# Two-layer AdaLN transformer kernel: bias split moved ahead in the setup, attention scores regrouped where no maxima are left, last statistics interleaved with the last additions

**Trace summary.** How to read it: one execution, slowest core, us unless ns; L and a number is a source line. 1 busy time by engine, 2 the same in 40 slices (tenths; PEclk the granted TensorE clock), 3 DMA queues, 4 the chain that set the end, 5 groups by cost and what they waited for, 6 DMA issues and landing times. The chain is left out here.

```text
span 4228.0 us, 71082 instructions
## 1 busy us (share of the span) xinstructions
PE 3919.3 (93%) x25408; PEld 1561.6 (37%) x25408; DVE 3730.7 (88%) x6455; ACT 2852.3 (67%) x5527; POOL 460.2 (11%) x595
## 2 busy tenths in 40 slices
PE   7777669799999999999999999999999998499999
PEld 4444335422222223222223322222332222266666
DVE  7666875599999998999999999999899993699997
ACT  3444666538888886888887788888688887244443
POOL 1222004200000000000000000000000000233332
PEclk9888779979999999999999999999999999799999
DMA  3000004512212121212122112122112121000000
GB/s 121 0 0 0 0 8 159 176 33 56 58 51 63 53 59 44 59 51 63 53 59 57 46 51 65 50 60 58 45 51 64 52 59 28 21 16 17 16 17 18
DMA packets 268691, 206.98 MB, mean 49 GB/s; under 512 B 177344, under 2 KB 229318, under 8 KB 267337
## 3 DMA queue, kind: packets, MB, share of 16 engines
q1 hardware_dynamic: 268360, 202.71, 16.7%
HBM read 142.32 MB, written 59.24 MB: 48 GB/s over the span
## 5 line engine op out<-in xcount | busy, mean ns | idle before, releaser
L1267 DVE TENSOR_REDUCE a_pieces<-ps 128x1 f32<-128x512 f32 x4096 | 2542.7, 682 | 56.6 <-PE ps L1376 48.0
L1354 ACT ACTIVATE a_prob<-ps 128x512 f32<-128x512 f32 x4096 | 2117.3, 604 | 470.9 <-PE ps L1408 470.9
L1376 PE MATMUL ps<-a_ka,a_qa 48*128 48x512 bf16 x4096 | 1344.0, 387 | 22.5 <-DMA a_ka<-qk_parts 21.5
L1402 PE MATMUL ps<-a_qa,a_ka 48*128 48x512 bf16 x4096 | 1170.2, 380 | 14.1 <-ACT a_prob L1354 14.1
L1408 PE MATMUL ps<-a_qb,a_kb 50*128 50x512 bf16 x4096 | 1163.0, 378 | 3.6 <-DMA a_qb<-a_topT 3.6
L1425 PE MATMUL ps<-a_prob,a_vh 128*32 128x512 f32 x8192 | 1092.7, 605 | 0.7 <-ACT a_prob L1354 0.7
L1402 PEld LDWEIGHTS ps<-a_qa,a_ka 48*128 48x128 bf16 x4096 | 291.3, 94 | 986.9 <-ACT a_prob L1354 850.2
L1376 PEld LDWEIGHTS ps<-a_ka,a_qa 48*128 48x128 bf16 x4096 | 310.0, 94 | 366.5 <-DVE a_pieces L1267 240.2
L1408 PEld LDWEIGHTS ps<-a_qb,a_kb 50*128 50x128 bf16 x4096 | 292.5, 95 | 240.8 <-issue 5.1
L1804 PE MATMUL ps<-f_w_gu,f_xT 128*128 128x512 f32 (+1 forms) x768 | 325.9, 561 | 1.9 <-ACT f_xT L1602 1.8
L1316 POOL CAST a_top_hi<-a_top 128x16 bf16<-128x16 f32 x64 | 12.6, 196 | 2321.9 <-DVE a_top L1270 2321.9
(11 more groups left out here) (210 smaller groups left out, 3477.4 us busy)
## 6 DMA issues: line engine op xcount, KB each, us to landing
qk_parts<-p_parts SPq DMA_DIRECT2D x64, 384.0 KB, 2.8
a_qb<-qk_parts SPq DMA_DIRECT2D x128, 192.0 KB
a_kb<-qk_parts SPq DMA_DIRECT2D x384, 64.0 KB
a_qa<-qk_parts SPq DMA_DIRECT2D x128, 128.0 KB
a_ka<-qk_parts SPq DMA_DIRECT2D x128, 128.0 KB
o_rows<-a_o_raw SPq DMA_DIRECT2D x64, 256.0 KB, 13.1
x<-in_L_attn_x SPq DMA_DIRECT2D x4, 2048.0 KB, 14.8
v_rows<-p_v SPq DMA_DIRECT2D x16, 512.0 KB, 3.4
```

What stands on the lines that cost most here:

```text
L1267: step_read.done(dve.tensor_reduce(pieces[:, n % 2, index // GB, index % GB:index % GB + 1], bank, AX_X, ALU.max))
L1354: units_out.done(act.activation(prob[:, g % 2, q, :], ps[:, u % S_BANKS, :], ACT.Exp, scale=0.25))
L1376: ins = pe.matmul(bank, qa[rows, r, t * P:(t + 1) * P], ka[rows, r, key:key + GN], start=True, stop=True)
L1402: pe.matmul(to, ka[rows, r, keys], qa[rows, r, tokens], start=True, stop=False)
```

**Timings so far.**

| | us |
|---|---|
| time before, median of 3 runs (lowest, highest) | 4224.26 (4219.55, 4224.49) |
| profiled execution: own time / span | 4229.77 / 4228.0 |
| TensorE busy in the span | 3919.3 (93%) |
| VectorE busy | 3730.7 (88%) |
| ScalarE busy | 2852.3 (67%) |
| GpSimd busy | 460.2 (11%) |

**Task.**

```python
mod = (_silu(L0_c) @ L0_wmod).reshape(L0_c.shape[0], 6, 1, -1)      # the same for layer 1
h = _layernorm(x, axis=-1) * (1 + ca) + sa
x = x + ga * _L0_attn_ref(h, W_qk, b_qk, lepe_w, lepe_b)           # qk = x @ W_qk.T + b_qk; elu + 1; linear attention
h = _layernorm(x, axis=-1) * (1 + cb) + sb
x = x + gb * _L0_ffn_ref(h, ...)
...
def _L1_attn_ref(x, Wq, Wk, Wv, Wp, bp):
    ...
    attn = jnp.einsum('bhqd,bhkd->bhqk', q, k) * scale             # 4 x 16 heads, 2048 x 2048 each
    attn = jax.nn.softmax(attn, axis=-1)
    o = jnp.einsum('bhqk,bhkd->bhqd', attn, v)
    ...
    out = jnp.einsum('bgc,oc->bgo', o, Wp) + bp
```

**Change tried.** Three places are touched. In the setup, the small constants and weights of the first attention are loaded ahead of the second transfer of x, the identity matrix gets a semaphore of its own and is loaded later, and the bias split stands between the first two groups of statistics. In the attention, where a slot has no maxima, score 3 is made together with score 2, on rows 64, ahead of the weighing; the order of the units follows. At the end of the attention, the statistics of two tiles are taken right after the addition that completes them.

```diff
--- before.py
+++ after.py
@@ -267,7 +267,7 @@
         c_loaded, const_loaded, silu, spread, rows, gate_rows, copied, o_sem, var_ready, std_ready = (
             sem(n) for n in ("c_loaded", "const_loaded", "silu", "spread", "rows", "gate_rows", "copied", "order", "var_ready",
                              "std_ready"))
-        b2_zero = sem("b2_zero")
+        b2_zero, ident_loaded = sem("b2_zero"), sem("ident_loaded")
         w_loaded = [sem(f"w_loaded{layer}") for layer in range(LAYERS)]
         x_loaded = [sem(f"x_loaded{b}") for b in range(B)]
         CW = 3 * D // 2
@@ -289,12 +289,12 @@
 
             load_w(0)
             load_x(0)
+            sp.dma_start(core.part[:, :], d["part"]).then_inc(const_loaded, 16)
+            weights.load(sp, d, const_loaded)
             load_x(1)
             load_w(1)
-            sp.dma_start(core.ident[:, :], d["ident"]).then_inc(const_loaded, 16)
-            sp.dma_start(core.part[:, :], d["part"]).then_inc(const_loaded, 16)
-            weights.load(sp, d, const_loaded)
             load_x(2)
+            sp.dma_start(core.ident[:, :], d["ident"]).then_inc(ident_loaded, 16)
             load_x(3)
             next_weights.load(sp, d, b2_zero)
 
@@ -355,6 +355,8 @@
                 tile_stats(order, core, range(b * TB, (b + 1) * TB))
 
             stats(0)
+            dve.wait_ge(const_loaded, 16 * (1 + weights.LOADS))
+            weights.prepare(order, core)
             stats(1)
             dve.wait_ge(copied, ROWS)
             finish_modulation(order, mods[0], sign)
@@ -364,10 +366,9 @@
                 order(dve.tensor_scalar(core.scaleT[:, 0, c, :], core.ps[:, 4 + c, B:2 * B], 1.0, None, ALU.add))
                 order(dve.tensor_copy(core.scaleT[:, 1, c, :], core.ps[:, 4 + c, 2 * B:3 * B]))
             floor_gates(order, core.gateT[:, :, :], sT[:, :, :])
-            dve.wait_ge(const_loaded, 16 * (2 + weights.LOADS))
-            weights.prepare(order, core)
             stats(2)
             stats(3)
+            dve.wait_ge(ident_loaded, 16)
             finish_stats(order, core, var_ready, std_ready)
 
 
@@ -1108,7 +1109,8 @@
     UNITS = [("turn", 0, 0)] + [("score", 0, q) for q in range(GB)]
     for g in range(SLOTS):
         ahead = [("score", g + 1, q) for q in range(GB) if g + 1 < SLOTS]
-        UNITS += ahead[0:3] + [("turn", n, 0) for n in TURNS[g]] + ahead[3:4]
+        early = 3 if WIDE[g] else 4
+        UNITS += ahead[0:early] + [("turn", n, 0) for n in TURNS[g]] + ahead[early:4]
     UNIT = {unit: u for u, unit in enumerate(UNITS)}
 
     with ExitStack() as ctx:
@@ -1294,9 +1296,8 @@
             invert(HEADS - 1)
             for one in LAST_STEPS:
                 step(*one)
-            for tile in range(T - TB, T):
-                step_read.ready(dve, NUMBER["product", tile // TB, (tile % TB) // 2])
-                tile_stats(order, core, [tile])
+                step_read.ready(dve, NUMBER[one])
+                tile_stats(order, core, [one[1] * TB + 2 * one[2] + j for j in range(2)])
             finish_stats(order, core, var_ready, std_ready)
 
         @block.gpsimd
@@ -1442,13 +1443,15 @@
                 for part in range(2):
                     if g + 1 < SLOTS:
                         score(g + 1, 2, part, 0)
+                        if not WIDE[g]:
+                            score(g + 1, 3, part, 64)
                     for one in beside[part:part + 1]:
                         step(*one, half=64)
                 weigh(g)
                 for n in TURNS[g]:
                     turn(n)
                 for part in range(2):
-                    if g + 1 < SLOTS:
+                    if g + 1 < SLOTS and WIDE[g]:
                         score(g + 1, 3, part, 0)
                     for one in beside[2 + part:3 + part]:
                         step(*one, half=64)
```

**Predicted.** VectorE was taken to set the setup's end, a loop through score 3 the last slots, and statistics the attention's end. Gains 2.2 + 6.8 + 4.65 = 13.7 us off 4224.3 give about 4210.5 us, range 4205 to 4217.

**After the run.** About level: a run takes 0.26% less time than it did.

| | before | after |
|---|---|---|
| median of 20 runs each, us (lowest, highest) | 4225.91 (4217.9, 4232.56) | 4213.5 (4208.19, 4222.66) |
| ratio to before, 95% interval | | 0.9974 (0.9968 to 0.9981) |
| span of the profiled execution, us | 4228.0 | 4218.7 |

The ratio is a gain of 11.0 us of 4225.9, between 8.0 and 13.5 by the interval; the two medians lie 12.4 us apart, inside it. The three places that the change touches can be measured one by one in the traces, as stretches between fixed events: the start of the next stage behind the setup (its first memset on VectorE), the stretch from the last reduction of maxima to the last copy of weighed values, from there to the last addition, and from that to the addition that begins the mean.

The account below looks back on a forecast made before the run.

Parts of the forecast that it names:

- the two large terms: Last attention slots: score 3 before the weighing, 6.8 us; attention's end: statistics moved into waits between additions, 4.65 us.
- The setup term: Setup: bias split moved into VectorE's idle time costs nothing; gain capped by ScalarE's square root wait of 2.22 us: 2.2 us.
- the term of the scores: Last attention slots: score 3 before the preceding weighing cuts the loop, ScalarE becomes the limit; 6.8 of 7.0 us idle goes.
- The statistics: Attention's end: fourteen of 16 statistics move into 1.85 us waits between additions, two remain; gain 4.65 us, all on the path.
- the way in which the term could fail altogether: Last slots: scores stay bound by banks that exponentials free; with late modulation weights, about 4220 us; same 0.12.
- its weights would come late: Setup: reordered loads bring the second layer's modulation weights after TensorE wants them; with bank-bound scores, about 4220 us; same 0.12.

**Why the prediction was right on the whole, and where its terms were off.**

**The measured outcome.** The change takes 11.0 us (8.0 to 13.5) off 4225.9, a ratio of 0.9974. The main cause lies at the end of the softmax attention, in two waits that the change cuts: regrouping the scores in the last 22 slots shortens the stretch from the last reduction of maxima to the last copy of weighed values by 5.14 us, and interleaving the last statistics takes 4.45 us off what stands behind the last addition. Each was measured alone, with the rest as before: with the scores alone the stretch of the last slots was 49.08 us instead of 54.22, exactly as in the whole change, and with the statistics alone it took 1.51 us from the last addition to the first step behind the statistics (the mean) instead of 5.96. The forecast had been a gain of 13.7 us, to 4210.5 us with a range of 4205 to 4217; the median measured is 4213.5, and the 13.7 lie just above the interval of the gain. The waits that the two large terms named were the right ones. The setup term was not paid in the profiled run, and the term of the scores came near by two errors that partly cancel.

**The statistics (forecast 4.65 us, measured 4.45 alone and 4.44 in the whole change).** The step was that two statistics fit into VectorE's wait between two additions, which TensorE spaces at 2.54 us. They do: the wait fell from 1.85 to 1.06 us and the spacing stayed. The small miss is in what remains behind the last addition: the pair takes 0.75 us, and it first has to wait for that addition to end, which statistics of earlier tiles had not had to.

**The scores (forecast 6.8 us, measured 5.14).** The step was that making score 3 ahead of the weighing cuts a loop (weighing, score 3, its exponential, weighing), after which ScalarE is never idle. The loop was cut: a slot fell from 2.41 to 2.15 us. What was mis-sized is the rest, in two ways. First, ScalarE's idle time for scores fell from 7.0 to 2.6 us and not to nearly nothing, because scores 2 and 3 now come so early that they wait for the banks that the exponentials of the slot before have yet to free; in every second slot their weight loads wait 0.18 and 0.40 us for that. With three more banks for the scores in these slots the waits went, a slot took 1.97 us and the stretch 45.43 us, 3.65 less again. The prediction had named the banks as the way in which the term could fail altogether, and put nothing for them into the sum. Second, ScalarE's 7.0 us of idle were taken as all that could be gained, while the run with three more banks gained 8.79 us in this stretch (54.22 to 45.43). An exponential lasts 0.60 us but begins 0.49 us after the one before when its scores are ready (eight in a row take 4.04 us), so each break in the row costs about 0.1 us more than the idle that the profile counts: before the change a slot was 2.07 us of exponentials and 0.34 us of idle, and in the unbroken row it is 1.97 us. The ceiling was too low and the banks were left out, and that the forecast of 6.8 us still came within a quarter is in part luck. The Trainium skill says, in "TensorEngine Tiling (Array Packing)", section "PSUM Bottleneck", that packing the array speeds up TensorE but not the emptying of its banks, which after a fourfold speedup may become the limit. Here two scores stand beside each other, and the trace agrees in so far as TensorE waited those 0.18 and 0.40 us for banks to be emptied; with four banks their number was the limit and not yet the rate of the exponentials, since ScalarE still idled 2.6 us, and only 0.3 us with seven.

**The setup (forecast 2.2 us, measured 0.12 in the profiled run).** The setup computes two layers of modulation rows on TensorE, piece by piece, and ScalarE copies each piece out before it loads its table and takes the square root on which the stage's end hangs. The step was that taking the 2.9 us bias split out of VectorE's path lets the square root come earlier by ScalarE's wait of 2.22 us. VectorE did come 2.5 us earlier. But it was taken for granted that ScalarE's own path keeps its times, and it did not: TensorE's clock fell to 0.50 for about 3.4 us at the end of the small matmuls between the two modulation layers, and ScalarE's last copy came 2.09 us later than before the change. With the table load behind it, the square root stood at 59.16 us instead of 59.28, hardly earlier, although VectorE no longer held it. The fall accounts for 1.69 us of the delay; 0.40 us were there before it, when the first layer ended, at a time that differs between traces (its last copy began between 31.56 and 32.74 us, both ends with the old loads). Without the fall the square root of this trace would have come at about 57.5 us, 1.8 us earlier than before; this is an estimate, 59.16 us less the 1.69. The reordered loads did not make the second layer late, although the prediction feared that its weights would come late: with the same loads and the clock at 1.00, in the run with seven banks, the square root came at 57.11 us instead of 59.28, and the next stage began at 59.32 us instead of 61.49, the forecast 2.2 us. So the term is right where the clock holds and is lost where it falls. In three traces with the new loads and the small matmuls in their place it fell twice; in three with the old loads not once. That the new loads are not needed for it is shown: with the small matmuls computed twice, it fell under the old loads as well. What decides is not shown. In the three traces with a fall the small matmuls began at 32.15 us or later, in the four that kept the clock with the small matmuls in one stretch at 31.79 or earlier. Whether the change makes the fall likelier, by moving work a fraction of a microsecond, stays open with so few traces; by time alone the setup part gives 0.9991 (0.9982 to 1.0), which holds both no gain and the full 2.2 us.

**What was left out.** The profiled run showed another 0.84 us between the last copy and the last addition. The matmuls of the last projection begin with the clock at 0.50, after a pause of some 12 us, and run at 0.50 for a time that differs from trace to trace: about 8.4 us before, 6.5 us after, and 4.3 us with the setup changed alone, which left this place untouched. Over eight traces the stretch took 34.44 to 36.43 us. The four with the new loads have the four shortest (34.44 to 35.61), the four with the old loads the four longest (36.19 to 36.43); no run shows how loads 3.5 ms earlier could do that, and with four traces each chance is not excluded. The sum had no term for it.

**What to carry to other kernels.**

Where two engines hand a stage's end to each other, taking work off one gains no more than the other's slack, and that slack must be read together with what can delay the other engine, its clock too. When a loop is cut by making work earlier, count the buffers that the earlier work now needs at once: here four banks instead of seven cost 3.65 us of what was there to gain. And where the rest of a kernel differs by some 10 us from run to run, compare stretches between fixed events of the trace: the last slots repeated within 0.01 us, while the timed ratios of the setup alone and of the scores alone could not be told from none.

**What the runs showed of the hardware that was not expected.**

TensorE's clock fell with the engine busy in every window of one microsecond (1.00). A stretch of 24 matmuls of 128x4 took 2.7 to 2.8 us, and at its end the granted clock fell to 0.50 for about 3.4 us in two of six traces with that stretch as it is; with the stretch doubled, in one trace, the clock fell some 2.9 us after its beginning, in the middle of it, and stayed at 0.50 for about 10 us. In three parts of 0.95 us each, between matmuls of 128x384, it held at 1.00 in the one trace of it. A fall of 3.4 us cost the copies behind it 1.69 us in both traces. ScalarE's exponentials of 128x512 last 0.60 us each and follow each other every 0.49 us when their scores are ready.
